# Moving work between the steps of a scan loop: convolution, SiLU session, drives, norm

## What was changed

The constants that place the work are changed. POOL keeps 8 drives a unit, further apart. ACT makes 13 drives instead of 14; the step that leaves its list becomes one of DVE's (42 to 43 a unit). The taps of the convolution are placed one by one from step 5 to 26 (before: three consecutive steps from each of 5, 8, 10, 13, 21, 24, 26, 29), the SiLU session goes from step 33 to 28, and the norm of a later chunk from steps 22 to 28 to steps 12 to 16. The step in which PE adds two products, to catch up with its lag, goes from the 5th of a group to the 7th (8th in the last group), and until then it adds none from the 4th on (the one before: none in the 4th). D times x and the forward y enter the sum at other steps; the loads of the forward y and the stores of z move with them.

```diff
-POOL_STEPS = (2, 4, 18, 20, 34, 40, 50, 52)
-ACT_STEPS = (9, 11, 13, 15, 25, 27, 29, 31, 42, 44, 46, 59, 60, 62)
+POOL_STEPS = (2, 6, 18, 22, 34, 38, 50, 55)
+ACT_STEPS = (9, 11, 13, 15, 25, 27, 29, 41, 43, 46, 59, 61, 63)
-CONV_AT = (5, 8, 10, 13, 21, 24, 26, 29)
+CONV = ((5, 0, (0,)), (6, 0, (1,)), (7, 0, (2,)), (7, 1, (0,)), (8, 1, (1,)), (9, 1, (2,)), (10, 2, (0,)), (11, 2, (1,)),
+        (12, 2, (2,)), (12, 3, (0,)), (13, 3, (1,)), (14, 3, (2,)), (15, 4, (0,)), (16, 4, (1, 2)),
+        (21, 5, (0, 1)), (22, 5, (2,)), (23, 6, (0,)), (24, 6, (1, 2)), (25, 7, (0,)), (26, 7, (1, 2)))
+CONV_TAKEN_AT = (7, 9, 12, 14, 16, 22, 24, 26)
+CONVS_FIRST = 5
+SILU_AT = 28
-Z_AT = (58, 61, 63)
+Z_AT = (58, 60, 62)
+SKIP_AT = (12, 28, 43, 63)
+FWD_LOAD_AT = (1, 11, 32, 43)
+FWD_ADD_AT = ((5, 8), (27, 28), (37, 39), (59, 61))
+CATCH_UP_AT = (6, 6, 6, 7)
...
 # PE, in unit(u, j, s)
-                    o = (s - LAG) % NS
-                    if o == 1 and s > NS:
+                    m, o = divmod(j, NS)
+                    if s >= LAG + 1 and LAG < o <= CATCH_UP_AT[m]:
                         reduce(s - LAG - 1)
-                    if s >= LAG and (o > 0 or s == LAG):
+                    if s >= LAG and (o < LAG or o >= CATCH_UP_AT[m]):
                         reduce(s - LAG)
-                    if unit_of(u)[2] and j % NS in (6, 7):
-                        add_fwd(u, j // NS, j % NS - 6)
-                    if j % NS == 12:
-                        add_skip(CT * u + j // NS)
+                    if unit_of(u)[2] and j in FWD_ADD_AT[m]:
+                        add_fwd(u, m, FWD_ADD_AT[m].index(j))
+                    if j == SKIP_AT[m]:
+                        add_skip(CT * u + m)
...
 # ACT, in unit(u, j, s)
-                        if j == 22:
+                        if j == 12:
                             power(q)
-                        if j == 28:
+                        if j == 16:
                             scale(q)
...
-                    if j == 33:
+                    if j == SILU_AT:
                         if v is not None:
                             silu_xc(v, (0, 1))
...
 # POOL
-                    if j == 24 and q is not None:
+                    if j == 14 and q is not None:
                         root(q)
```

## What the kernel has to compute

```python
xn = x * rsqrt(mean(x * x) + EPS) * norm_w
xi, z = split(xn @ in_proj_w.T)
xc = silu(causal_dwconv(xi, conv_w) + conv_b)          # 4 taps
dt, Bm, Cm = split(xc @ xproj_w.T)                     # 16, 16, 16
delta = softplus(dt @ dtproj_w.T + dtproj_b)
h[t] = exp(delta[t] * A) * h[t-1] + (delta[t] * xc[t]) * Bm[t]     # per channel, 16 states
y[t] = sum_n(h[t, n] * Cm[t, n]) + D * xc[t]
# afterwards: y = 0.5 * y_f + 0.5 * y_b, times silu(z), out_proj, residual, norm, experts, norm
```

## Baseline

| what | value |
|---|---|
| median of 3 runs | 4402.03 us |
| profiled execution, its own time | 4413.32 us |
| its span | 4411.5 us |
| DVE busy | 3798.9 us, 86% |
| PE busy | 3545.5 us, 80% |
| POOL busy | 3247.2 us, 74% |
| ACT busy | 2735.0 us, 62% |
| first and last scan with ACT's decay start | 127.9 and 3618.2 us |
| granted PE clock, mean | 0.9 |

### Its profile

The page is one execution under the profiler, slowest core; times in us unless marked ns, Lnnn a source line. Parts: engine busy times, 40 slices in busy tenths (PEclk is TensorE's granted clock), DMA queues, the critical chain, the costliest instruction groups (busy, mean ns, idle before and its releaser), DMA issues. The chain is left out here.

```text
span 4411.5 us, 52021 instructions
## 1 busy us (share of the span) xinstructions
PE 3545.5 (80%) x16960; PEld 2278.5 (52%) x16960; DVE 3798.9 (86%) x3323; ACT 2735.0 (62%) x4802; POOL 3247.2 (74%) x1477
## 2 busy tenths in 40 slices
PE   7878788878787878787878787867687668999998
PEld 3455555555555555555555555545455445555554
DVE  1899998999899999999999999999998985666666
ACT  4677777777777777777777777776777741111110
POOL 0889898989898989898989898989898970000000
PEclk9889888988898999998999899989898878999999
DMA  4566666666666666666666666655565653121110
GB/s 140 177 203 209 208 214 210 216 210 203 203 203 206 215 217 211 213 205 205 203 210 212 217 212 208 208 189 199 193 210 183 207 188 120 58 82 61 57 62 15
DMA packets 342841, 789.99 MB, mean 179 GB/s; under 512 B 32008, under 2 KB 157456, under 8 KB 338480
## 3 DMA queue, kind: packets, MB, share of 16 engines
q1 hardware_dynamic: 342576, 786.80, 53.4%
HBM read 709.10 MB, written 77.59 MB: 178 GB/s over the span
## 5 line engine op out<-in xcount | busy, mean ns | idle before, releaser
L1127 POOL TENSOR_TENSOR state<-state,c_sb 128x1024 f32<-128x1024 f32 x1024 | 2456.4, 2420 | 311.0 <-ACT carry L861 166.6
L587 PEld LDWEIGHTS y_ps<-ident,state 128*128 128x128 f32 x8192 | 1061.4, 155 | 600.1 <-issue 337.1
L587 PE MATMUL y_ps<-ident,state 128*128 128x128 f32 x8192 | 1211.8, 299 | 126.9 <-POOL state L1127 124.7
L847 ACT ACTIVATE decay<-delta,neg_a 128x1024 f32<-128x1024 f32 x896 | 1021.8, 1141 | 369.7 <-DVE state L1041 366.9
L1041 DVE TENSOR_TENSOR_SCAN state<-decay,carry,u_ps 128x1024 f32<-128x1024 f32 x448 | 1044.3, 2342 | 12.4
L1041 DVE TENSOR_TENSOR_SCAN state<-decay,u_ps 128x1024 f32<-128x1024 f32 x448 | 1017.9, 2282 | 12.6
L1017 DVE TENSOR_TENSOR u_ps<-dx,u_ps 128x1024 f32<-128x1024 f32 x672 | 813.4, 1210 | 154.1 <-PE u_ps L549 154.0
L549 PE MATMUL u_ps<-parts,row_sel 128*128 128x512 bf16 x1344 | 452.5, 422 | 267.0 <-DVE state L1041 264.5
L1319 POOL TENSOR_SCALAR rs<-mv 128x4 f32<-128x4 f32 x32 | 7.3, 230 | 733.5 <-DVE mv L1492 733.5
L837 ACT ACTIVATE dxs<-dxT,bT 128x128 f32<-128x128 f32 x1792 | 544.8, 387 | 0.0
L1390 PE MATMUL pE<-w_exp,x1T 128*128 128x512 f32 x1024 | 472.0, 610 | 53.0 <-DVE v L1576 53.0
(11 more groups left out here) (133 smaller groups left out, 3933.7 us busy)
## 6 DMA issues: line engine op xcount, KB each, us to landing
c_sb<-bc_rows SPq DMA_DIRECT2D x1024, 512.0 KB, 4.5
decay<-bc_rows SPq DMA_DIRECT2D x128, 512.0 KB, 3.8
win<-xi_all SPq DMA_DIRECT2D x24, 1030.0 KB, 8.0
xi_all<-io SPq DMA_DIRECT2D x64, 256.0 KB, 4.3
y_half<-ys SPq DMA_DIRECT2D x64, 256.0 KB, 4.7
y_fwd<-y_half SPq DMA_DIRECT2D x64, 256.0 KB, 4.7
y_all<-ys SPq DMA_DIRECT2D x64, 256.0 KB, 4.4
y<-y_all SPq DMA_DIRECT2D x16, 1024.0 KB, 4.9
```

The source lines that it names most:

```text
L587: last = nc.tensor.matmul(y_ps[:, k * P:(k + 1) * P], state[:, r % RING, k * P:(k + 1) * P], ident[:, :], is_transpose=True, start=(n == 0 ...
L847: nc.scalar.activation(decay[:, s % DECAYS, :], delta[:, g % 2, :], ACT.Exp, scale=neg_a[:, unit_of(u)[2], m, n:n + 1]).then_inc(decay_rea ...
L1127: nc.gpsimd.tensor_tensor(out=state[:, s % RING, :], in0=state[:, s % RING, :], in1=c_sb[:, s % CRING, :], op=ALU.mult).then_inc(hc_ready, 1)
```

## Forecast, written ahead of the run

The prediction took VectorE (DVE) to bound the kernel through the units. Its sum was 4402 - 90 (stall) - 10 (POOL's drives) + 19 (added DVE drives) + 5 (new waits) = 4326 us, range 4285 to 4372 us.

## On the chip

The kernel now needs 3.0% less time.

The changed kernel took 4271.42 us (median of 4 runs, 4269.74 to 4272.30), against 4401.55 us before: a ratio of 0.9697 (95% interval 0.9677 to 0.9717), 130 us less.

What follows compares the result with a forecast made beforehand.

Steps and rivals of the forecast that it cites:

- the stall: Each unit, behind the SiLU session at step 33: DVE waits about 6 us for PE's spreads; moving it saves 90 us.
- the small waits: New waits where denser convolution, later double step and moved additions fill PE more: 5 us allowed as a cost.
- The condition: Session at step 28: PE has nothing queued needing ACT, no ACT drive due between steps 30 and 40; no size.
- The price of the drive: One more drive a unit on DVE: costs 16 x 1.21 us = 19 us.
- POOL's drives: DVE's waits for POOL's drives in the units: spreading the drives saves some 10 of 22.9 us.
- POOL would take part of DVE's gain: In the units, POOL, close behind DVE, takes some gain where it must catch up after its waits; no size.
- My own terms: Changes forecast in the units: stall -90, POOL's drives -10, one more DVE drive a unit +19, new waits +5 us.
- The rival's story: Spreads late by about a microsecond, 64 times; POOL gives back half the stall's gain: 4440 us; slower-side chance 0.04.

## Review

### Why the prediction missed its range: the stall was right, the small waits and the unchanged code were not

**The main cause.** Of the 142 us between the two profiles, 104 lie in the units (the recurrence) and 38 in the expert part behind it. The larger part of the units' gain is the SiLU session, ACT's block of 7 us that made PE late with the spreads (its copies of B's row over the partitions, which DVE multiplies): DVE's waits for them fell from 136.5 to 13.6 us, and counted step by step in the timeline 92 us of them stood in steps 37 to 39, behind the session at step 33. With the session alone put back to step 33, the changed kernel took 4332.66 us, 61 us more. By medians the whole gain can be walked in three steps: from 4405.27 us to 4366.40 us, 39 us, by 16 memsets that only shift code; from there to 4332.66 us, 34 us, by everything of the change but the session; and to 4271.42 us, 61 us, by the session.

**The stall and its path: right.** I said that the session stood between the two evictions of the turned dx, that PE held the spreads back behind a projection that waited for the second one, and that moving it to step 28 would end this, for 90 us. The stall went, 92 us of waits, and came back with the session, at 70 us with the rest of the change in place.

**The condition: right, and more important than it looked.** I named in passing that ACT has no drive due between steps 30 and 40. Without that the move is worth nothing: with the convolution, the session and the norm moved but step 31's drive still ACT's, the kernel took 4404.78 us, because DVE waited 78.7 us in 15 stalls for that drive, scaled right behind the session. With this one drive given to DVE it took 4307.41 us. That is 97 us by the medians; the two profiles lie 110 us apart, 68 of them in the units and 42 in the expert part, which the 16 added drives shortened as below.

**The price of the drive: right as busy time, too low by itself.** I put one more drive a unit on DVE at 19 us. DVE's drives went from 813.4 to 831.7 us. With that drive alone moved, in the old schedule, the kernel took 4393.27 us, 27 us more than the old schedule with 16 memsets, whose expert part is as short (24 us in the units of the two profiles).

**The small waits: wrong sign.** I allowed 5 us for new waits, as PE has fuller steps. In fact the waits for spreads that had nothing to do with the session fell as well (136.5 - 92 = about 44 us before, 13.6 us after), and those for POOL's drives from 22.9 to 11.8 us (I had said 10 us less). They stood in two places above all: some 18 us at steps 21 to 23, where the norm's squares were, and 13 us at steps 45 to 47. Moving the preparation away halved the first (9 us left) and left the second at 13 us; with ACT's and POOL's drives at their new steps they were 3 us and next to nothing, while 12 us had come about step 51. Those new steps, with the preparation already moved, took the kernel from 4307.41 to 4270.76 us. (They are not all further apart: of POOL's pairs, 34 and 40 became 34 and 38.)

**Left out: DVE's last step of softplus.** It took 1842 ns in the mean before and 2327 ns afterwards, 64 times: 31 us more on DVE, which hides part of the gain. It is not the operation that has changed but what POOL does beside it. With the preparation moved but the drives at their old steps it took 116.7 us in sum, with the drives at their new steps 136.9 us, and 148.9 us in the changed kernel. I had said that POOL would take part of DVE's gain, and set no term for it.

**Left out: the expert part, 38 us.** This is the step that put the time outside the range: without these 38 us the kernel would have taken about 4310 us, inside 4285 to 4372 us. My sum started from the old time and had no term for the unchanged code behind the units, 793 us, as if it were a constant. But the 16 more drives shift all of DVE's code behind them, and with it the loop of the expert part. With 16 memsets of one column put into the kernel before, and nothing else, it took 4366.40 us instead of 4405.27, and its expert part 755.5 instead of 793.3 us. In all kernels with 16 more DVE instructions that part took 752 to 756 us, in the two without them 793 and 794. The time stood in five gaps of 4.8 us, at the loop's jumps back, in which DVE waited for nothing that the profile shows. PE runs dry there too (6.49 us before its next matmul at 3824.12 us, against 1.73 us in the changed kernel), its granted clock is 0.51 for 7 us afterwards, and over 600 us of the loop 0.96 instead of 1.00, so that a gap costs about 38.4 / 5 = 7.7 us.

**The sum for the units.** Spreads -126, POOL's drives -11, the 16 drives +18, softplus's last step +31, its wait for POOL -7 make -95 us; measured were -104. My own terms for them came to -76 us. The 9 us that are left are no more than the distance between the two profiles of the old schedule (3490.3 and, with the memsets, 3481.3 us); by the medians, too, the units gained 4366.40 - 4271.42 = 95 us.

**The rival's story did not come.** I had feared that the denser convolution and the later double step would delay each group's spreads by a microsecond, 64 times, and that POOL would give back half of the stall's gain. From 200 to 3500 us DVE waited for a spread only 18 times, 13.6 us in all and never over 1.1 us, and for POOL's drives less than before. What POOL did take back are the 31 us of the softplus step.

**Worth nothing here.** With the double step, D times x, the forward y and the stores of z put back the kernel takes 4270.76 us, the changed kernel's own time. The new places of the convolution and the norm were not tried apart from each other, nor alone in the old schedule, so what each is worth stays open.

### What to carry to other kernels

A long block on an engine that serves the bottleneck (here 7 us of SiLU and two table loads) is free only where nothing that the others need soon is queued behind it: look at what follows the block in program order, over as many steps as it lasts, and move that too, or the stall only changes its name. When the number of instructions ahead of a loop changes, measure the loop by itself, before and after: a difference there is no merit of the change, and a few empty instructions can bring it about. Before trusting a sum, price all the bottleneck's small waits, not only the tall one.

### What the runs showed of the hardware that I had not expected

**A loop's jump back can hold an engine for 4.8 us, and the code ahead of the loop decides whether it does.** In the kernel before, DVE stood still for 4.8 us at each of the five jumps, with 28 packets in the queue that loads instructions over 600 us; 16 instructions more ahead of the loop, and the gaps were gone and the packets were 5 or 6. The Trainium skill, "Runtime: NRT & Kernel Launch", section "Instruction fetch mechanics", says that the instruction memory of most engines (PE's is larger) holds two blocks of 16 KiB, 256 instructions each, and that a jump to a target outside the two forces a load before the engine can go on. By that rule a loop's cost depends on how it lies across the blocks; the runs agree with it in that a shift by 16 instructions takes away the gaps and most of the packets (28 before, 5 or 6 afterwards). Where the blocks' edges lie in this program no run here shows.

**DVE's last step of softplus waits until POOL's operation beside it has ended.** Timeline of the changed kernel:

```profile
1961.02 5.66 POOL L1132 TENSOR_TENSOR state<-state,c_sb 128x1024 f32<-128x1024 f32 x2
1961.10 3.37 DVE L1013 SCALAR_TENSOR_TENSOR series<-logs,series 128x1024 f32<-128x1024 f32 x1
```

Begun just behind a product of POOL (2.42 us in the mean), it took 3.37 us: about the rest of that product and then 1.1 us of its own. Two of POOL's products took 5.66 instead of 4.7 us. Its shortest execution is 1.20 us. The scans and drives, which have an operand in PSUM, kept their times beside POOL: over the whole span none took more than 2.35 and 1.23 us. The Trainium skill, "SBUF — State Buffer", section "Who interferes with whom", says that a DVE instruction with two inputs in SBUF contends with a GpSimd instruction that reads SBUF, and one with at most one such input, outside the two-port modes, does not; the trace agrees with both (3.37 us against 1.20 us for the softplus step, no drive over 1.23 us). How long the step takes depends on where in POOL's operation it begins: over 1.5 us in 41 of 64 executions of the changed kernel, in 29 before. POOL's idle time does not explain this by itself: before its products it fell from 311.0 to 208.6 us with the change, but with the preparation moved and the drives at their old steps it was 239.7 us, and the step no longer than before (116.7 us in sum).
